# Two banks for the n gate's sums, the score transpose first in TensorE's round, and one copy for the chain counts of both lanes

## The diff under test

The n gate's sums alternate between two banks, so the input sum of step t waits for step t - 2 rather than t - 1; the bank comes free as layer 0's product moves into a quarter of another. In TensorE's list the score spread goes ahead of the r gate's input sum, and the n gate's input sum ahead of the row gather. In VectorE's list the second step of the n gate follows the first directly; the two small `mean_rstd` steps, which stood between them, come behind. The chain counts of both lanes are copied by one ScalarE instruction, with one sum over both, and share one pair of semaphores.

```diff
-        bR, bZ, bN, bPrep, bSB, bXA, bW, bO = banks
+        bR, bZ, bN0, bPrep, bSB, bXA, bW, bN1 = banks
+        bN = (bN0, bN1)
...
             def chain_copies(t):
-                for lane in range(2):
-                    m, hop = chain_hop(t, lane)
-                    if m is None:
-                        continue
-                    for other in both_lanes:
-                        act.wait_ge(s_pow_ps[other], HOPS * m + hop + 1)
-                    src = bPrep[:, lane * P:(lane + 1) * P]
-                    if hop == 0:
-                        a.activation(flag_t[:, lane, :], src, ACT.Copy).then_inc(s_pow[lane], 1)
-                    elif hop < FIRST_SWEEPS - 1:
-                        a.activation(power[:, lane, hop % 2, :], src, ACT.Copy).then_inc(s_pow[lane], 1)
-                    else:
-                        a.activation(power[:, lane, hop % 2, :], src, ACT.Copy, accum_out=found[:, lane, hop - FIRST_SWEEPS + 1, m:m + 1]).then_inc(s_pow[lane], 1)
+                m, hop = chain_hop(t)
+                if m is None:
+                    return
+                act.wait_ge(s_pow_ps, HOPS * m + hop + 1)
+                src = bPrep[:, 0:LANES * P]
+                if hop == 0:
+                    a.activation(flat(flag_t), src, ACT.Copy).then_inc(s_pow, 1)
+                elif hop < FIRST_SWEEPS - 1:
+                    a.activation(flat(power[:, hop % 2, :, :]), src, ACT.Copy).then_inc(s_pow, 1)
+                else:
+                    a.activation(flat(power[:, hop % 2, :, :]), src, ACT.Copy,
+                                 accum_out=found[:, hop - FIRST_SWEEPS + 1, m:m + 1]).then_inc(s_pow, 1)
...
-            pipeline(ROUNDS, [(GRU, chain(gate_n)), (2, chain(second(mean_rstd_a))), (GRU + 6, own(mean_rstd_b)), (GRU, chain(gate_n2)), (6, chain(rank)), (0, chain(stats_a)),
+            pipeline(ROUNDS, [(GRU, chain(gate_n)), (GRU, chain(gate_n2)), (2, chain(second(mean_rstd_a))), (GRU + 6, own(mean_rstd_b)), (6, chain(rank)), (0, chain(stats_a)),
...
             def gru_in_n(t):
+                need(pe, pre_done, t - 1)
                 if t == 0:
                     pe.wait_ge(s_setp, 3)
-                need(pe, pre_done, t)
-                add(bN[:, 0:P], w_t[:, W_IH + 2, :], xa_s[:, t % XN, 0, :], True).then_inc(n_gi, 1)
+                add(bN[t % 2][:, 0:P], w_t[:, W_IH + 2, :], xa_s[:, t % XN, 0, :], True)
...
-                mm(bO[:, 0:P], xa_s[:, t % XN, 1, :], wn_s[:, g % 2, :], start=True, stop=True).then_inc(out_ps, 1)
+                mm(bW[:, 3 * P:4 * P], xa_s[:, t % XN, 1, :], wn_s[:, g % 2, :], start=True, stop=True).then_inc(out_ps, 1)
...
-            pipeline(ROUNDS, [(GRU, chain(gru_state)), (GRU, chain(gru_state_w)), (GRU - 1, chain(gru_in_r)), (6, chain(spread)),
-                             (7, chain(pick_rows)), (1, prep_chains), (GRU - 1, chain(gru_in_z)), (GRU - 1, chain(gru_in_n)),
+            pipeline(ROUNDS, [(GRU, chain(gru_state)), (GRU, chain(gru_state_w)), (6, chain(spread)), (GRU - 1, chain(gru_in_r)), (GRU - 1, chain(gru_in_n)),
+                             (7, chain(pick_rows)), (1, prep_chains), (GRU - 1, chain(gru_in_z)),
```

More of the change, by code:

```diff
@@ L120, in graph_layers @@
         power = sb("power", [P, 2, 2, P], BF16)
-        found = sb("found", [P, LANES, len(MORE_SWEEPS), NBK])
+        found = sb("found", [P, len(MORE_SWEEPS), NBK])
         more_f = sb("more_f", [1, len(MORE_SWEEPS), NBK])
@@ L177, in graph_layers @@
         s_flag = sem("flags_ready")
-        s_pow_ps, s_pow = [sem(f"power_product{i}") for i in range(2)], [sem(f"power_copied{i}") for i in range(2)]
+        s_pow_ps, s_pow = sem("power_products"), sem("powers_copied")
         s_cnt_ps, s_more, s_last = sem("chains_counted"), sem("more_ready"), sem("last_rows_ready")
@@ L189, in graph_layers @@
         r_done, z_done, n_done = sem("r_ready"), sem("z_ready"), sem("n_ready")
-        n_gi = sem("n_gate_input_sum")
+        xa_used = sem("gate_inputs_of_xa")
         hn_done, pre_done, zo_done = sem("hn_scaled"), sem("n_input_ready"), sem("zw_ready")
@@ L257, in graph_layers, with chain_hop @@
         CLEAR = 4
-        def chain_hop(t, lane):
+        def chain_hop(t):
             m, hop = divmod(t - CHAIN_AT, HOPS)
@@ L562, in copy_weights1 @@
                 act.wait_ge(s_wt_ps, 3)
-                a.activation(bcol[:, 0:6], bO[:, 0:6], ACT.Copy).then_inc(s_wt_sb, 1)
+                a.activation(bcol[:, 0:6], bN1[:, 0:6], ACT.Copy).then_inc(s_wt_sb, 1)
                 act.wait_ge(s_wt_sb, 2)
@@ L614, in copy_xa @@
                 act.wait_ge(xa_ps, t + 1)
-                need(act, n_gi, t - XN + 1)
+                need(act, xa_used, t - XN + 1)
                 need(act, out_ps, own_last(t - XN + 1))
@@ L789, in biases @@
                     dve.wait_ge(s_setp, 2)
-                    v.tensor_scalar(z_bias[:, :], bN[:, P:P + T], bias[:, 1:2], None, ALU.add).then_inc(s_setp, 1)
+                    v.tensor_scalar(z_bias[:, :], bN0[:, P:P + T], bias[:, 1:2], None, ALU.add).then_inc(s_setp, 1)
             def biases1(t):
@@ L801, in r_biases @@
                     dve.wait_ge(s_spread, 3)
-                    v.tensor_copy(br_bc[:, :], bN[:, 0:P]).then_inc(s_rb, 1)
+                    v.tensor_copy(br_bc[:, :], bN0[:, 0:P]).then_inc(s_rb, 1)
             dve.wait_ge(s_const, 10)
@@ L848, in gate_n @@
                 dve.wait_ge(r_done, t + 1)
-                v.scalar_tensor_tensor(out=hn_s[:, :], in0=bN[:, P:2 * P], scalar=bcol[:, 5:6], in1=r_s[:, :],
+                v.scalar_tensor_tensor(out=hn_s[:, :], in0=bN[t % 2][:, P:2 * P], scalar=bcol[:, 5:6], in1=r_s[:, :],
                                        op0=ALU.add, op1=ALU.mult).then_inc(hn_done, 1)
@@ L854, in gate_n2 @@
                 need(dve, n_done, t)
-                v.scalar_tensor_tensor(out=pre_s[:, :], in0=bN[:, 0:P], scalar=bcol[:, 2:3], in1=hn_s[:, :],
+                v.scalar_tensor_tensor(out=pre_s[:, :], in0=bN[t % 2][:, 0:P], scalar=bcol[:, 2:3], in1=hn_s[:, :],
                                        op0=ALU.add, op1=ALU.add).then_inc(pre_done, 1)
@@ L872, in x1 @@
                 dve.wait_ge(out_ps, g + 1)
-                v.tensor_tensor(x_of(g), x_of(g), bO[:, 0:P], ALU.add).then_inc(x1_done, 1)
+                v.tensor_tensor(x_of(g), x_of(g), bW[:, 3 * P:4 * P], ALU.add).then_inc(x1_done, 1)
             def stats_b(t, g):
@@ L928, in link_flags @@
             def link_flags(t):
-                for lane in range(2):
-                    m, hop = chain_hop(t, lane)
-                    if hop == 0:
+                m, hop = chain_hop(t)
+                if hop == 0:
+                    for lane in both_lanes:
                         dve.wait_ge(s_masked, LANES * m + lane + 1)
-                        need(dve, s_pow_ps[lane], HOPS * m)
+                        need(dve, s_pow_ps, HOPS * m)
                         v.tensor_scalar(link_flag[:, lane, :], link(lane, m, m), 0.0, None, ALU.not_equal).then_inc(s_flag, 1)
@@ L1107, in _ @@
             pe.wait_ge(s_brload, 32)
-            mm(bN[:, 0:P], ones_rows[:, :], br_rows[:, :], start=True, stop=True).then_inc(s_spread, 1)
+            mm(bN0[:, 0:P], ones_rows[:, :], br_rows[:, :], start=True, stop=True).then_inc(s_spread, 1)
             pe.wait_ge(s_hload, 16)
-            mm(bN[:, P:P + T], ones_rows[0:1, :], hold_row[:, :], start=True, stop=True).then_inc(s_spread, 1)
+            mm(bN0[:, P:P + T], ones_rows[0:1, :], hold_row[:, :], start=True, stop=True).then_inc(s_spread, 1)
             keep_busy(4)
@@ L1128, in turn_weights1 @@
                 pe.wait_ge(s_bload[0], 16 * 2)
-                turn(bO[:, 0:6], b_nat[0:6, :], ident[0:6, 0:6]).then_inc(s_wt_ps, 1)
+                turn(bN1[:, 0:6], b_nat[0:6, :], ident[0:6, 0:6]).then_inc(s_wt_ps, 1)
             def turn_weights2(t):
@@ L1173, in gru_in_z @@
                 need(pe, z_done, t)
-                add(bZ[:, 0:P], w_t[:, W_IH + 1, :], xa_s[:, t % XN, 0, :], True)
+                add(bZ[:, 0:P], w_t[:, W_IH + 1, :], xa_s[:, t % XN, 0, :], True).then_inc(xa_used, 1)
             def gru_in_n(t):
+                need(pe, pre_done, t - 1)
                 if t == 0:
                     pe.wait_ge(s_setp, 3)
-                need(pe, pre_done, t)
-                add(bN[:, 0:P], w_t[:, W_IH + 2, :], xa_s[:, t % XN, 0, :], True).then_inc(n_gi, 1)
+                add(bN[t % 2][:, 0:P], w_t[:, W_IH + 2, :], xa_s[:, t % XN, 0, :], True)
             def gru_kept(t):
@@ L1198, in gru_state_w @@
                 pe.wait_ge(w_ready, t + 1)
-                add(bN[:, P:2 * P], w_t[:, W_HH + 2, :], w_s[:, t % 2, :]).then_inc(n_ps, 1)
+                add(bN[t % 2][:, P:2 * P], w_t[:, W_HH + 2, :], w_s[:, t % 2, :]).then_inc(n_ps, 1)
                 add(bZ[:, 0:P], w_t[:, W_HH + 1, :], w_s[:, t % 2, :]).then_inc(z_ps, 1)
@@ L1217, in turn_h @@
                 pe.wait_ge(wn_sb, min(g + 2, G))
+                pe.wait_ge(x1_done, min(g + 2, G))
```

(18 more changed lines are left out.)

## The computation

```python
h = relu(layernorm(x))                              # per graph
def step(W, (x, A)):                                # L0, scanned over the 64 graphs
    score = x @ pool_p / norm(pool_p)
    vals, idx = top_k(score, 128)                   # a sort of the 128 nodes
    x_hat = x[idx] * tanh(vals)[:, None]
    r = sigmoid(x_hat @ W_ir.T + b_ir + W @ W_hr.T + b_hr)
    z = sigmoid(x_hat @ W_iz.T + b_iz + W @ W_hz.T + b_hz)
    n = tanh   (x_hat @ W_in.T + b_in + r * (W @ W_hn.T + b_hn))
    W = (1 - z) * n + z * W
    return W, A @ (x @ W)                           # added to x
```

## The kernel as it stood

| what | before |
|---|---|
| time, median of 3 runs | 300.3 us (300.03 to 302.35) |
| the profiled execution's own time, and its span | 300.87 us, 298.9 us |
| spans of the cores | 283.2 to 298.9 us |
| busy share PE, DVE, ACT, POOL | 92%, 73%, 70%, 31% |
| 80 to 120 us: PE, DVE, ACT busy | 39.62, 36.05, 38.36 of 40 us |
| 120 to 140 us: PE, DVE, ACT busy | 19.92, 18.00, 19.35 of 20 us |
| `omz_s` reads by DVE (one per step) in each 15 us from 30 to 165 us | 6 |
| granted clock of TensorE, 20 to 180 us | 1.00 |

### One profiled run, no edit

How to read it: one execution, slowest core, us unless ns; L and a number is a source line. 1 busy time by engine, 2 the same in 40 slices (tenths; PEclk the granted TensorE clock), 3 DMA queues, 4 the chain that set the end, 5 groups by cost and what they waited for, 6 DMA issues and landing times. The chain is left out here.

```text
span 298.9 us, 8081 instructions; the slowest of 8 cores (283.2 to 298.9 us)
## 1 busy us (share of the span) xinstructions
PE 275.0 (92%) x2095; PEld 255.9 (86%) x2095; DVE 217.4 (73%) x1055; ACT 210.6 (70%) x798; POOL 92.0 (31%) x211
## 2 busy tenths in 40 slices
PE   5799999999999999999999968998999989969774
PEld 4599998999898999999999957898999988968653
DVE  2489999999898998898999853455555557661852
ACT  1579897998899999999988753654646544527631
POOL 4245434447464644353443210000000003022630
PEclk9689999999999999999999995999999999979968
DMA  5987001211100000000000000000000000000002
GB/s 131 220 220 180 3 1 37 50 27 43 27 4 0 3 4 0 4 0 4 0 3 1 2 1 1 2 0 6 19 2 22 0 14 10 0 3 3 0 18 60
DMA packets 18911, 8.45 MB, mean 28 GB/s; under 512 B 4373, under 2 KB 18856, under 8 KB 18856
## 3 DMA queue, kind: packets, MB, share of 16 engines
q1 hardware_dynamic: 17892, 7.35, 10.2%
q10 hardware_dynamic: 964, 0.46, 0.6%
HBM read 6.37 MB, written 1.05 MB: 25 GB/s over the span
## 5 line engine op out<-in xcount | busy, mean ns | idle before, releaser
L1114 PE MATMUL bank<-xa_s,w_t 128*128 128x128 f32 x384 | 68.9, 287 | 0.7 <-DVE pre_s L855 0.3
L1114 PEld LDWEIGHTS bank<-xa_s,w_t 128*128 128x128 f32 x384 | 57.7, 200 | 2.3 <-DVE pre_s L855 0.8
L491 POOL TENSOR_TENSOR zw_s<-z_s,w_s 128x128 f32<-128x128 f32 x64 | 29.2, 456 | 67.4 <-ACT z_s L588 67.2
L1114 PE MATMUL bank<-w_s,w_t 128*128 128x128 f32 x258 | 43.9, 293 | 0.0
L1114 PEld LDWEIGHTS bank<-w_s,w_t 128*128 128x128 f32 x258 | 33.8, 191 | 1.5 <-DVE w_s L869 0.2
L602 ACT ACTIVATE h_a<-x_res,rs_a 128x128 f32<-128x128 f32 x64 | 30.8, 482 | 5.2 <-DVE rs_a L822 5.2
L700 ACT ACTIVATE r<-bank 128x128 f32<-128x128 f32 x40 | 11.1, 278 | 31.2 <-PE bank L1114 31.2
L849 DVE SCALAR_TENSOR_TENSOR hn_s<-bank,bcol,r_s 128x128 f32<-128x128 f32 x64 | 22.3, 349 | 11.1 <-ACT r_s L579 6.5
L1114 PE MATMUL bank<-m_s,w_t 128*128 128x128 f32 x126 | 27.3, 299 | 0.1
L457 POOL TENSOR_TENSOR rs_a<-rs_a,mhalf 128x2 f32<-128x2 f32 x32 | 25.6, 799 | 2.5
L1157 PE MATMUL bank<-pick,h_a 128*128 128x128 f32 x128 | 25.2, 280 | 0.0
(11 more groups left out here) (193 smaller groups left out, 760.7 us busy)
## 6 DMA issues: line engine op xcount, KB each, us to landing
x_res<-in_x_dram SPq DMA_DIRECT2D x15, 256.0 KB, 6.8
adj_s<-in_adj_dram SPq DMA_DIRECT2D x4, 128.0 KB, 7.2
adjn_scr<-low_s SPq DMA_DIRECT2D x1, 512.0 KB, 4.1
out_dram<-o_s SPq DMA_DIRECT2D x4, 128.0 KB, 2.1
h_own<-h_rows SPq DMA_DIRECT2D x24, 16.0 KB, 1.8
x_res<-in_x_dram SPq DMA_DIRECT2D x2, 128.0 KB, 3.5
w<-in_L_gnn_W_dram SPq DMA_DIRECT2D x2, 128.0 KB, 2.2
w_nat<-in_L_gnn_W_ih_dram ACTq DMA_DIRECT2D x1, 192.0 KB, 4.9
```

The lines of the kernel that those rows point to most:

```text
L491: g_.tensor_tensor(zw_s[:, :], z_s[:, :], w_s[:, t % 2, :], ALU.mult).then_inc(zo_done, 1)
L1114: return mm(out_, l, r, start=start, stop=True, skip_group_check=True)
```

## A guess before measuring

Recurrence of 64 rounds, with the state loop through TensorE, TensorE's list, and VectorE's and ScalarE's lists nearly tied. TensorE -3, ScalarE -1.5, displaced step +1.7 sum to -2.8 us: 297.5 us, range 293.5 to 301.5 us.

## Timing with the edit

Run time went up by 1.8%.

The kernel became slower: 306.13 us (median of 4 runs, 303.48 to 308.21) against 300.16 us of the kernel before, timed beside it. The ratio is 1.0176, with a 95% interval of 1.012 to 1.0232, so about 5 us more. The forecast was 297.5 us, with a range of 293.5 to 301.5 us.

A forecast was written before the change was run, and what follows sets the result against it.

The forecast's parts named there:

- cost of the displaced step: VectorE's list: mean_rstd, 0.16 us every second round, delays rank, statistics and new state; up to 5 us, charged 1.7 us.
- strongest way to the slower side: VectorE's list sets the round: displaced step +5 us, other gains only idle, 303 to 304 us; slower by over 1%: 0.13.
- TensorE's order: TensorE's list: spread inside the 2.1 us sigmoid wait, one transpose fewer before state product; about 3 us, second bank included.
- ScalarE's single copy: ScalarE's list: two summing copies and reads, 942 ns, become one each, 586 ns; saves 3 us, half reaching the loop: 1.5 us.

## Afterwards

### Why the prediction was wrong

**The main cause.** The kernel is slower because small VectorE instructions now wait inside GpSimd's product. The change moved two small VectorE steps (`mean_rstd`, at most two elements per partition, two inputs from SBUF) from between the two steps of the n gate to behind the second. There they start just after GpSimd has started its product z * W, 0.46 us on 128x128 elements, and mostly they don't finish before it. In the trace before (core 3), 3 of the 34 such steps from 20 to 166 us started inside that product; after (core 6), 28 of 34, and 27 of these ended within 0.02 us of its end. Their summed length rose from 5.9 to 11.9 us, which is nearly all of the 6.2 us that VectorE is busier. Everything behind them in VectorE's list, the product for the next state too, comes later. With VectorE's order put back alone the kernel took 299.78 us, with this order alone in the kernel before 305.0 us, and with the new order but those steps replaced by a reduction with one SBUF input 299.53 us, against 299.96 us of the kernel before beside them and the 306.13 us of the whole change. In the recurrence, from the first to the last product for the new state (core 2), VectorE's new order costs 162.1 - 157.7 = 4.4 us on top of the rest of the change; the rest alone gives 1.4 us, which leaves the 3.0 us by which it is longer. Put alone into the kernel before, it costs 162.7 - 159.1 = 3.6 us, so with it in place the rest gives only 0.6 us.

The Trainium skill, "SBUF — State Buffer", section "Who interferes with whom", states that a VectorE instruction with two SBUF inputs contends with a GpSimd instruction that reads SBUF. The same page of the Trainium skill, section "Summary: rules for kernel authors", states that the one issued second is blocked until the first is done. Where the small step comes second the trace agrees: 0.44 us with two inputs against 0.14 us with one, both started 0.04 us after GpSimd's product. The rank step agrees as well: it reads one tensor from PSUM and one from SBUF, is of the same operation as the small steps, and takes 0.34 to 0.35 us in the 56 of 64 rounds in which it starts inside the product. In the other direction hardly a wait shows: a GpSimd product that started 0.01 us after a small step took 0.47 us, and such a product takes 0.46 us otherwise.

**The forecast's cost of the displaced step: mis-sized, for want of the wait.** This is the step that failed most. The forecast said that the step had been hidden in VectorE's wait between the two n steps, which was right: the second n step starts 0.39 us after the first, at the median, with or without it (kernel before, core 3). It said too that by its own length the step would be in the way of rank, statistics and the new state, and charged 1.7 us, a third of 0.16 us in 32 rounds. The step's duration was taken from the place where it ran, next to nothing on GpSimd, and carried to a place where it ran beside something. It lasts 0.37 us at the median there, and the cost in the recurrence was 4.4 us. The sign of it stood in the trace before (core 3): one `mean_rstd` step had run into the product at its start, and took 0.41 us instead of 0.16.

```profile
47.64 0.45 POOL L491 TENSOR_TENSOR zw_s<-z_s,w_s 128x128 f32<-128x128 f32 x1 [0.24 <-ACT z_s L588]
47.70 0.41 DVE L822 SCALAR_TENSOR_TENSOR rs_a<-mv_a,rs_a 128x2 f32<-128x2 f32 x1
48.03 0.34 DVE L855 SCALAR_TENSOR_TENSOR pre_s<-bank,bcol,hn_s 128x128 f32<-128x128 f32 x1
```

It starts at 47.70 and ends at 48.11, with GpSimd's product at 48.09. Nor was it the product alone: five more of these steps started inside another GpSimd instruction that reads SBUF, ended within 0.02 us of its end and took 0.20 to 0.23 us. Beside a GpSimd instruction that only writes, a memset, the step took its usual 0.16 us. One round with a memset and one with such another instruction:

```profile
22.63 0.52 POOL L476 MEMSET links<- 128x512 f32 x1
22.72 0.16 DVE L822 SCALAR_TENSOR_TENSOR rs_a<-mv_a,rs_a 128x2 f32<-128x2 f32 x1
...
62.82 0.29 POOL L509 TENSOR_SCALAR_AFFINE_SELECT low_s<-low_s 128x128 f32<-128x128 f32 x1
62.90 0.23 DVE L822 SCALAR_TENSOR_TENSOR rs_a<-mv_a,rs_a 128x2 f32<-128x2 f32 x1
```

**The forecast's strongest way to the slower side: near in size, other in kind.** It said 303 to 304 us, with VectorE's list setting the round, the displaced step charged in full, 5 us, and no gain from the rest. By its own terms that sum is 300.3 + 5 = 305.3 us, close to the 306.13 us measured, but the closeness is luck. That picture needs the step's own 0.16 us to lengthen each second round. But a displaced step without the wait cost nothing: with one SBUF input the recurrence was 157.0 us, no longer than the 157.7 us with the steps in their old place. The loss came through the wait for GpSimd, which the forecast didn't name.

**TensorE's order, credited with 3 us: it gave nothing.** With VectorE's order put back, the recurrence was 157.7 us with TensorE's new order and 157.6 us with its old one. The 2.1 us for which TensorE waited for the r sigmoid (core 3; 1.9 us on core 6) were already down to 0.7 us in the kernel with TensorE's old order and the single copy and two banks, and stayed at 0.7 us with the new order; so the order had little left to fill. In both of these TensorE's loads waited 2.8 us on core 6 for the new state's product instead (0.4 us before). A reading of this that wasn't tried apart: what TensorE saves ahead of that product turns into a wait for it. In the changed kernel, with VectorE late, this wait is 8.2 us.

**ScalarE's single copy, credited with 1.5 us: not priced alone, and not seen in the time.** A summing copy of both lanes and its read took 372 + 199 = 571 ns against the 586 forecast. Together with the second bank, the copy shortened the recurrence by 1.4 to 1.5 us; the two weren't tried apart. The kernel with only these two parts of the change took 299.55 us, a ratio of 0.9983 with an interval of 0.9945 to 1.0022: 1.4 us of 300 lie within that. In its profile, and in that of VectorE's order put back, the first product for the new state, on the cores' mean, came 0.8 and 1.2 us later than before, which takes back half of the gain or more. What delays it wasn't tried.

**What stays open.** The recurrence and its later start make 3.1 + 0.7 us of the 5.1 us by which the mean span grew. The other 1.3 us lie behind the recurrence, in code that the change leaves alone. The same stretch lasted 113.0 to 114.7 us on the mean of the cores in the six profiles, so the 114.6 us of the changed kernel against 113.3 lie within what it varies by. Over all runs rather than one profile each, the median of the cores' mean span was 292.4 us for the kernel before (25 runs), 295.9 us with VectorE's new order alone, 292.6 us for the change with VectorE's order put back and 296.8 us for the whole change (timed apart from the others). So VectorE's new order costs 3.5 and 4.2 us there, about what it costs in the recurrence; that the slowest core's time rises by 1.5 to 2 us more than the cores' mean stays open.

### What to carry to other kernels

A small instruction has the length of its place. Before moving a VectorE instruction that reads two tensors of SBUF, look in the timeline at what GpSimd does at the place it moves to; if they meet, it can last as long as GpSimd's instruction, and all of VectorE's list waits behind it. Such a wait isn't idle time in the profile but busy time: look for the same instruction with two lengths, and for an end that falls together with an end on GpSimd.

Idle time of one engine in a loop of several isn't what a change gains there: here TensorE's 2.1 us before the r sigmoid went down to 0.7 us, and its wait for the new state's product grew. Ask which engine the loop waits for next.

### What the runs showed of the hardware

A VectorE instruction with two SBUF inputs, of 2 elements per partition, took 0.44 us beside a GpSimd product of 0.46 us and ended within 0.02 us of it; a reduction of the same size that reads one tensor of SBUF took 0.14 us in the same place. A 128x128 VectorE instruction with one input from PSUM and one from SBUF took its usual 0.34 us inside such a product, and the small one with two SBUF inputs its usual 0.16 us beside a GpSimd memset. The profile counts the wait as VectorE's busy time: 223.6 us against 217.4, with the same 1055 instructions. The length went by how much of GpSimd's product was still ahead: a step that started 0.03 us after it took 0.44 us, one that started 0.25 us after it 0.23 us.
